# Gather tiles placed between the scatters of a mixture-of-experts kernel, and its last four index products run as one

## What was changed

The one-hot tiles `hot_b` and `hot_id` get a place for each of the 8 experts, so their reuse no longer waits, and `hot_a` gets two. On TensorE the index products of experts 2 and 3 run as one call, and those of experts 4 to 7 as one call between `fc2` of expert 0 and `fc1` of expert 1; before, 4 and 5 stood ahead of `fc2` of expert 0, and 6 and 7 between the halves of `fc2` of expert 1. VectorE's order follows. `gather` takes a list of tiles, and GpSimd issues 15 gather tiles before scatter 0 and the other 17 in small groups between the scatters. The last threshold round reads three columns instead of four.

```diff
--- before.py
+++ after.py
@@ -39,6 +39,7 @@
 ROUNDS = BITS // 2
 SQ = 2
 HOT = 4
+BATCH = 4
 WARM = 10
 RU = 6
 BW, AW = 32, K // 32
@@ -125,9 +126,9 @@
         iota_b = sb("iota_b", [P, BW, B], I16)
         iota_a = sb("iota_a", [P, AW, B], I16)
         token = sb("token", [P, B], F16)
-        hot_b = sb("hot_b", [P, HOT, BW, B], F16)
-        hot_a = sb("hot_a", [P, HOT, AW, B], F16)
-        hot_id = sb("hot_id", [P, HOT, AW, B], F16)
+        hot_b = sb("hot_b", [P, E, BW, B], F16)
+        hot_a = sb("hot_a", [P, 2, AW, B], F16)
+        hot_id = sb("hot_id", [P, E, AW, B], F16)
         idx = sb("idx", [P, E, KT], U32)
         w1t = sb("w1t", [P, 2, F])
         w2t = sb("w2t", [P, E, FC, D])
@@ -290,11 +291,12 @@
                 pool.tensor_tensor(pg[:, hs, ONE], var[:, hs], half[:, hs], ALU.pow).then_inc(rstd_ready, 1)
             pool.wait_ge(table_out, 16 * NC)
 
-            def gather(e):
-                pool.wait_ge(idx_ready, e + 1)
-                if e >= 3:
-                    pool.wait_ge(gathered[e % 2], ((e - 1) // 2) * (16 * KT))
-                for j in range(KT):
+            def gather(e, tiles):
+                if tiles[0] == 0:
+                    pool.wait_ge(idx_ready, e + 1)
+                    if e >= 3:
+                        pool.wait_ge(gathered[e % 2], ((e - 1) // 2) * (16 * KT))
+                for j in tiles:
                     pool.indirect_dma_start(zg[:, e, j, :], None, table,
                                             bass.IndirectOffsetOnAxis(ap=idx[:, e, j:j + 1], axis=0)
                                             ).then_inc(gathered[e % 2] if e else gathered_0[j // 2], 16)
@@ -310,13 +312,24 @@
                     pool.indirect_dma_start(out, bass.IndirectOffsetOnAxis(ap=idx[:, e, j:j + 1], axis=0),
                                             o[:, e, j, :], None, compute_op=ALU.add).then_inc(scattered, 16)
 
-            ahead = 4
-            for e in range(ahead):
-                gather(e)
-            for e in range(E):
+            for e in range(3):
+                gather(e, range(KT))
+            gather(3, range(0, 3))
+            scatter(0)
+            gather(3, range(3, 4))
+            gather(4, range(0, 3))
+            scatter(1)
+            gather(4, range(3, 4))
+            gather(5, range(0, 2))
+            scatter(2)
+            gather(5, range(2, 4))
+            gather(6, range(0, 1))
+            scatter(3)
+            gather(6, range(1, 4))
+            scatter(4)
+            gather(7, range(KT))
+            for e in range(5, E):
                 scatter(e)
-                if e + ahead < E:
-                    gather(e + ahead)
 
         @blk.scalar
         def _(act):
@@ -506,7 +519,8 @@
                                     ).then_inc(state_ready, 1)
                     dve.wait_ge(state_ready, r + 1)
                 dve.wait_ge(cnt_mm, r + 1)
-                dve.scalar_tensor_tensor(pick[:, 0, 0:4], ps_cnt[:, 0:4], K - 0.5, state[:, u, 0:4], ALU.is_ge, ALU.mult,
+                n = 4 if more else 3
+                dve.scalar_tensor_tensor(pick[:, 0, 0:n], ps_cnt[:, 0:n], K - 0.5, state[:, u, 0:n], ALU.is_ge, ALU.mult,
                                          accum_out=state[:, 1 - u, 0:1]).then_inc(low_ready, 1)
                 if more:
                     dve.scalar_tensor_tensor(pick[:, 1, :], ps_cnt[:, 1:6], K - 0.5, state[:, u, RW - 3:RW + 2], ALU.is_ge,
@@ -548,18 +562,21 @@
             slots(slice(0, 1))
             dve.wait_ge(iota_ready, 3)
 
+            def hot_digits(e):
+
+                dve.tensor_tensor(hot_a[:, e % 2], slot_a[:, e, None, :].to_broadcast([P, AW, B]), iota_a[:],
+                                  ALU.is_equal).then_inc(hot_dv, 1)
+                dve.tensor_tensor(hot_b[:, e], slot_b[:, e, None, :].to_broadcast([P, BW, B]), iota_b[:],
+                                  ALU.is_equal).then_inc(hot_ready, 1)
+
+            def hot_tokens(e):
+                dve.wait_ge(hot_dv, e + 1)
+                dve.tensor_tensor(hot_id[:, e], hot_a[:, e % 2], token[:, None, :].to_broadcast([P, AW, B]),
+                                  ALU.mult).then_inc(hot_ready, 1)
+
             def one_hots(e):
-
-                u = e % HOT
-                if e >= HOT:
-                    dve.wait_ge(idx_mm, e - HOT + 1)
-                dve.tensor_tensor(hot_a[:, u], slot_a[:, e, None, :].to_broadcast([P, AW, B]), iota_a[:],
-                                  ALU.is_equal).then_inc(hot_dv, 1)
-                dve.tensor_tensor(hot_b[:, u], slot_b[:, e, None, :].to_broadcast([P, BW, B]), iota_b[:],
-                                  ALU.is_equal).then_inc(hot_ready, 1)
-                dve.wait_ge(hot_dv, e + 1)
-                dve.tensor_tensor(hot_id[:, u], hot_a[:, u], token[:, None, :].to_broadcast([P, AW, B]),
-                                  ALU.mult).then_inc(hot_ready, 1)
+                hot_digits(e)
+                hot_tokens(e)
 
             def indices(e, at=0):
 
@@ -605,36 +622,35 @@
 
             one_hots(0)
             slots(slice(1, E))
+            hot_digits(1)
             indices(0)
-            one_hots(1)
+            hot_tokens(1)
             one_hots(2)
+            one_hots(3)
             indices(1)
-            one_hots(3)
+            one_hots(4)
+            norm(0, 0, first[0])
             indices(2)
-            norm(0, 0, first[0])
             affine(0, 0, first[0])
-            indices(3)
+            indices(3, AW)
             norm(0, 0, first[1])
             affine(0, 0, first[1])
-            one_hots(4)
             one_hots(5)
+            one_hots(6)
+            one_hots(7)
             norm(1, 1)
-            indices(4)
             affine(1, 1)
             dve.wait_ge(b2_in, 16)
             finish(0, 0)
             norm(2, 0)
-            indices(5)
             finish(0, 1)
+            for e in range(BATCH, E):
+                indices(e, (e - BATCH) * AW)
             affine(2, 0)
-            one_hots(6)
-            one_hots(7)
             norm(3, 1)
             finish(1, 0)
-            indices(6)
             finish(1, 1)
             affine(3, 1)
-            indices(7, AW)
 
             def expert(e, u):
                 norm(e + 2, u)
@@ -774,13 +790,13 @@
 
 
                 if e >= HOT:
-                    pe.wait_ge(idx_ready, e + n - HOT)
+                    pe.wait_ge(idx_ready, HOT)
                 pe.wait_ge(hot_ready, 2 * (e + n))
-                u, r = e % HOT, e % HOT * BW
+                r = e % HOT * BW
                 for t in range(B):
                     mm = pe.matmul(ps_idx[r:r + n * BW, 0:n * AW],
-                                   hot_b[:, u:u + n, :, t].rearrange("p e b -> p (e b)"),
-                                   hot_id[:, u:u + n, :, t].rearrange("p e a -> p (e a)"),
+                                   hot_b[:, e:e + n, :, t].rearrange("p e b -> p (e b)"),
+                                   hot_id[:, e:e + n, :, t].rearrange("p e a -> p (e a)"),
                                    start=(t == 0), stop=(t == B - 1))
                 mm.then_inc(idx_mm, n)
 
@@ -823,29 +839,24 @@
             compact(0)
             keep_warm(5, ps_f[FC - 1])
             compact(1)
-            keep_warm(3, ps_f[FC - 1])
-            compact(2)
-            keep_warm(3, ps_f[FC - 1])
-            compact(3)
+            keep_warm(2, ps_f[FC - 1])
+            compact(2, 2)
+            turn(0, 0, first[0])
             keep_warm(1, ps_f[FC - 1])
-            turn(0, 0, first[0])
-            keep_warm(2, ps_f[FC - 1])
             fc1(0, 0, early, first[0])
             turn(0, 0, first[1])
             fc1(0, 0, late, first[0])
             fc1(0, 0, range(FC), first[1])
-            compact(4)
-            compact(5)
             pe.wait_ge(w2_in, 16)
             fc2(0, 0, 0)
             turn(1, 1)
             fc2(0, 0, 1)
+            compact(BATCH, BATCH)
             fc1(1, 1, early)
             turn(2, 0)
             fc1(1, 1, late)
             fc1(2, 0, early)
             fc2(1, 1, 0)
-            compact(E - 2, 2)
             fc2(1, 1, 1)
             turn(3, 1)
```

## What the kernel has to compute

```python
# x: (32, 128, 128); itok_B_0_2: (32,), values 0 to 2; 8 experts, hidden size 512
def cond(hidden, W1, b1, v, prompt_type_ids):
    scores = einsum('bsa,a->bs', tanh(einsum('bsd,da->bsa', hidden, W1) + b1), v)
    mask = where(pt == 0, l <= j, where(pt == 1, l >= j, l != j))
    p = softmax(where(mask, scores[:, None, :], NEG_INF), axis=-1)
    return einsum('bjl,bld->bjd', p, hidden) / sum(mask, -1)[..., None]

def ffn(x, gate_w, ln_gamma, ln_beta, fc1s, b1s, fc2s, b2s):
    xf = x.reshape(-1, 128)                     # 4096 tokens
    k = 4096 // 8                               # 512 tokens for each expert
    scores = (tanh(xf @ gate_w.T) + 1.0) * 0.5
    vals, idx = top_k(scores.T, k)
    kept_w, flat_idx = vals.T, idx.T.reshape(-1)
    y = layernorm(xf[flat_idx].reshape(k, 8, 128), ln_gamma, ln_beta)
    h = gelu(einsum('knd,nfd->knf', y, fc1s) + b1s)
    o = (einsum('knf,ndf->knd', h, fc2s) + b2s) * kept_w[:, :, None]
    return xf.at[flat_idx].add(o.reshape(-1, 128)).reshape(x.shape)

out = x + ffn(cond(x, ...), ...)
```

## Where the time went without the edit

| what | value |
|---|---|
| measured time, median of 3 runs | 185.77 us |
| span of the profiled execution | 183.8 us |
| GpSimd (POOL) busy | 101.4 us, 55% |
| TensorE (PE) busy | 130.1 us, 71% |
| VectorE (DVE) busy | 90.4 us, 49% |
| ScalarE (ACT) busy | 50.8 us, 28% |
| scatter tiles, line 310 | 32, mean 1611 ns |
| gather tiles, line 298 | 32, mean 981 ns |
| warm-up products of TensorE, line 658 | 30, mean 529 ns |
| VectorE's wait ahead of expert 0's indices | 1.08 us |
| chain that ended last | POOL 31%, PE 30%, issue 19%, DVE 8% |

### One profiled run, no edit

The page is one execution under the profiler, slowest core; times in us unless marked ns, Lnnn a source line. Parts: engine busy times, 40 slices in busy tenths (PEclk is TensorE's granted clock), DMA queues, the critical chain, the costliest instruction groups (busy, mean ns, idle before and its releaser), DMA issues.

```text
span 183.8 us, 2748 instructions
## 1 busy us (share of the span) xinstructions
PE 130.1 (71%) x845; PEld 88.8 (48%) x845; DVE 90.4 (49%) x343; ACT 50.8 (28%) x135; POOL 101.4 (55%) x86
## 2 busy tenths in 40 slices
PE   7997989223258879999999999979299199900000
PEld 2242667211123546679849957747158148800000
DVE  1789975877877785381594165070250332210000
ACT  3020378288780000050071051423023032200000
POOL 4000076724015057776088788888887866676660
PEclk9999999955557955597899699999969969975555
DMA  3999945333702702214034254335234242414230
GB/s 98 392 309 327 439 170 187 122 108 90 156 0 76 174 17 65 61 48 122 0 36 75 49 98 49 106 31 105 50 34 102 45 38 22 42 15 38 19 33 9
DMA packets 21339, 18.19 MB, mean 99 GB/s; under 512 B 1744, under 2 KB 18512, under 8 KB 21200
## 3 DMA queue, kind: packets, MB, share of 16 engines
q1 hardware_dynamic: 15360, 13.57, 24.1%
q0 software_dynamic: 5632, 4.36, 17.6%
q10 hardware_dynamic: 336, 0.12, 0.3%
HBM read 11.59 MB, written 6.46 MB: 98 GB/s over the span
## 4 chain that ended last, share of the span: by engine, by line
POOL 31%; PE 30%; issue 19%; DVE 8%; DMA 4%; ACT 2%; ACTq 1%; POOLq 1%; DVEq 0%; SPq 0%
POOL out L310 23%; POOL zg L298 8%; PE pair L781 6%; PE quad L658 3%; PE quad L804 2%; DMA xTs<-in_xT 2%; PE quad L666 2%; PE pair L726 2%; PE bank L817 2%; DMA out<-xTs,idx 2%; ACT junk L362 2%; PE quad L726 2%; PE bank L712 1%; PE bank L714 1%; PE pair L751 1%
## 5 line engine op out<-in xcount | busy, mean ns | idle before, releaser
L310 POOL DMA_INDIRECT out<-xTs,idx x32 | 51.6, 1611 | 20.1 <-issue 8.5
L376 ACT ACTIVATE hT<-quad,pf 128x512 f32<-128x512 f32 x32 | 21.7, 688 | 81.1 <-PE quad L804 81.1
L298 POOL DMA_INDIRECT zg<-gather_table,idx x32 | 31.4, 981 | 17.5 <-issue 9.1
L817 PEld LDWEIGHTS bank<-w2t,hT 128*128 128x128 f32 x256 | 32.9, 208 | 3.4 <-issue 3.3
L817 PE MATMUL bank<-w2t,hT 128*128 128x128 f32 (+1 forms) x256 | 33.6, 293 | 0.0
L804 PE MATMUL quad<-yT,w1t 128*128 128x512 f32 (+1 forms) x72 | 32.8, 597 | 0.5 <-DVE yT L590 0.5
L278 POOL TENSOR_TENSOR res<-xa,pg 128x512 f32<-128x512 f32 x8 | 9.4, 1184 | 23.6 <-DVE pg L485 23.6
L804 PEld LDWEIGHTS quad<-yT,w1t 128*128 128x128 f32 x72 | 14.2, 213 | 13.5 <-issue 11.7
L582 DVE TENSOR_SCALAR zn<-zg 128x128 f32<-128x128 f32 (+1 forms) x32 | 9.8, 385 | 22.0 <-DMA zg<-gather_table,idx 21.7
L781 PEld LDWEIGHTS pair<-hot_id,hot_b 128*32 128x32 f16 (+1 forms) x224 | 14.7, 157 | 5.2 <-DVE hot_id L561 3.0
L781 PE MATMUL pair<-hot_id,hot_b 128*32 128x16 f16 (+1 forms) x224 | 15.3, 218 | 1.9 <-DVE hot_id L561 1.9
(11 more groups left out here) (132 smaller groups left out, 169.8 us busy)
## 6 DMA issues: line engine op xcount, KB each, us to landing
gather_table<-pg SPq DMA_DIRECT2D x4, 552.0 KB, 5.6
xTs<-in_xT SPq DMA_DIRECT2D x8, 256.0 KB, 5.2
xa<-in_x SPq DMA_DIRECT2D x4, 512.0 KB, 7.7
w1t<-in_fc1T SPq DMA_DIRECT2D x8, 256.0 KB, 3.2
w2t<-in_fc2T SPq DMA_DIRECT2D x1, 2048.0 KB, 10.2
out<-res SPq DMA_DIRECT2D x4, 512.0 KB, 3.4
b2t<-in_b2s SPq DMA_DIRECT2D x1, 512.0 KB, 11.0
zg<-gather_table,idx POOLq DMA_INDIRECT x32, 2.6
```

Source lines behind the costliest of these rows:

```text
L298: pool.indirect_dma_start(zg[:, e, j, :], None, table, bass.IndirectOffsetOnAxis(ap=idx[:, e, j:j + 1], axis=0)).then_inc(gathered[e % 2] ...
L310: pool.indirect_dma_start(out, bass.IndirectOffsetOnAxis(ap=idx[:, e, j:j + 1], axis=0), o[:, e, j, :], None, compute_op=ALU.add).then_inc ...
L376: act.activation(hT[:, u, c, :], ps_f[c], ACT.Gelu_apprx_tanh, bias=pf[:, bass.ds(e * FC + (B1S_ + c), 1)]).then_inc(gelu_ready, 1)
L817: mm = pe.matmul(ps_o[h][:, j * D:(j + 1) * D], hT[:, u, c, t * P:(t + 1) * P], w2t[:, bass.ds(e, 1), c, :].rearrange("p o d -> p (o d)"), ...
```

## Measured

Run time went up by 5.1%.

The changed kernel takes 195.34 us (median of 4 runs, 194.41 to 196.05) against 185.88 us before in the same runs: 9.5 us more, a ratio of 1.0507 with a 95% interval of 1.048 to 1.0534. It is slower.

A forecast was written before the change was run, and what follows sets the result against it. The prediction took GpSimd to set the pace from the first scatter on. Its terms summed as 185.8 - 4.9 + 12.9 + 1.25 - 1.6 = 193.4 us, with 190.0 to 196.5 us as the range.

The forecast's parts named there:

- GpSimd sets the pace from the first scatter on: GpSimd from the first scatter to the end: busy eight or nine tenths, scatter tiles 1.56 us, gather tiles 0.94 us.
- The front gets shorter: Before scatter 1: the 5.48 us wait ahead of scatter 0 shrinks, scatter 1 starts at 100.5 us, gaining 4.9 us.
- one step under it: Ahead of expert 1's output: four index products stand where two did, so scatter 1 was put at 100.5 us.
- New waits ahead of scatters 2 to 5: GpSimd waits for outputs held behind later experts' normalisation on VectorE: a 4.5 us path, new waits 12.9 us together.
- One more gather tile behind scatter 1: On GpSimd, one gather tile more falls behind scatter 1, adding 1.25 us.
- one wait fewer in the tail: In the tail one of three waits between scatters goes: 1.91 us less 0.30 us, kept to 1.6 us saved.
- the last two terms: One gather tile more behind scatter 1, adding 1.25 us, and one tail wait fewer, saving 1.6 us.
- The way to the other side: If gathers land early enough that VectorE never holds GpSimd back: near 180 us; chance of faster 0.05.

## Review

### Why the prediction was right

The prediction was 193.4 us with 190.0 to 196.5 us as its range, slower; the kernel took 195.34 us. The main cause of the loss is the order of the gather tiles together with the order of VectorE's stream. In that stream the normalisation of expert e + 2 stands ahead of the output of expert e. The change issues the last gather tile of expert e + 2 only after scatter e - 1, so scatter e waits for that tile's transfer and for VectorE's steps behind it. With the new gather order alone in the old kernel the time was 201.1 us, 15.4 us more than before; with the old gather order put back into the changed kernel it was 180.6 us; and with the new gather order kept, but the output placed ahead of the normalisation on VectorE, it was 182.5 us.

Point by point:

- **GpSimd sets the pace from the first scatter on.** Right, though its slices read seven or eight tenths there and not eight or nine. Its busy time is 101.4 us before and after, and the loss is idle time ahead of the scatters' first tiles.
- **The front gets shorter: scatter 1 at 100.5 us against 105.40 us, a gain of 4.9 us.** The size was near, at 99.88 us (5.5 us earlier), but one step under it failed. The prediction said that the index products of four experts, where two stood, would hold back expert 1's output. They ran as one run of 4.07 us, against 3.61 us for two experts before, and the wait that ended last was another one: for the fourth gather tile of expert 3, now behind scatter 0. VectorE waited 3.94 us for it, until 97.17 us, and had expert 1's output only after that:

```profile
97.17 1.12 DVE L599 TENSOR_SCALAR zn<-zg 128x128 f32<-128x128 f32 x4 [3.94 <-DMA zg<-gather_table,idx]
98.21 0.42 DVE L616 TENSOR_TENSOR osum<-bank,b2t 128x256 f32<-128x256 f32 x1
98.66 0.42 DVE L619 TENSOR_TENSOR xTs<-osum,zg 128x256 f32<-128x256 f32 x1
```

Scatter 1 waited 0.9 us beyond the usual 0.30 us. With the old gather order put back, VectorE took expert 1's result 1.99 us after TensorE had begun its second layer (95.14 to 97.13 us); in the changed kernel that layer began at 95.59 us, so I estimate that TensorE alone would have cost 0.3 us of the 0.9 us and the gather tile cost the other 0.6 us. That the gain came out near 4.9 us is in part luck. Scatter 0 started at 86.30 us and not near 85.5 us, and the forecast put 15.0 us between scatters 0 and 1, where it took 13.6 us. Within these, scatter 0's third tile took 1.57 us, where it took 2.62 us before, and the forecast had no term for that. With the old gather order put back, scatter 1 had no wait over 0.30 us.
- **New waits ahead of scatters 2 to 5, by how many gather tiles are left to fill 4.5 us: 1.6, 2.9, 4.2 and 4.2 us.** The mechanism was right and the size too small. Beyond the 0.30 us between any two tiles the waits were 2.2, 3.8, 4.8 and 4.8 us, together 15.6 us against 12.9 us. The mis-sized term is the step from VectorE's output to GpSimd's next issue, put at 0.35 us. For scatter 5 it took 162.42 - (161.19 + 0.42) = 0.81 us, and 0.80 or 0.81 us for scatters 2 to 4, which is 1.8 us over four scatters. It could have been read before: 91.64 - (90.37 + 0.42) = 0.85 us ahead of scatter 0. The rows of VectorE, before the change and after it:

```profile
90.37 0.42 DVE L602 TENSOR_TENSOR xTs<-osum,zg 128x256 f32<-128x256 f32 x1
```

```profile
161.19 0.42 DVE L619 TENSOR_TENSOR xTs<-osum,zg 128x256 f32 x1 [0.35 <-DVE osum L616]
```

Most of the other 0.9 us is two smaller terms. VectorE's steps from the normalisation to the output, put at 2.32 us, took 2.67 us for scatter 3 and 2.32 to 2.42 us for the others. The transfer, put at 1.83 us from the end of the gather instruction to the normalisation, measured 1.86 to 1.93 us.
- **One more gather tile behind scatter 1 (1.25 us), one wait fewer in the tail (1.6 us).** Right: three waits for the scatter before (1.91, 2.10, 2.11 us) became two (2.03, 2.12 us).
- **The sum.** With the measured start of scatter 1 and the measured new waits, and the last two terms as forecast, it is 185.9 - 5.5 + 15.6 + 1.25 - 1.6 = 195.6 us, against 195.34 us. The forecast was 1.9 us too low: new waits 2.7 us too small and a gain in front 0.6 us too small went opposite ways.
- **The way to the other side, near 180 us, if VectorE never holds GpSimd back.** It did not happen here, but the number was sound: with the old gather order put back, where VectorE held GpSimd back nowhere from scatter 0 on, it was 180.6 us; with VectorE's output moved ahead of the normalisation it was 182.5 us.

The Trainium skill bears on the transfer in the page "DMA: Bandwidth & Descriptors", section "Anatomy of one DMA — SWDGE (gpsimd) path": a DMA from GpSimd has a fixed cost of about 2.0 us, most of it completion rather than setup. The trace has a time of that order: from the start of the gather instruction to landing the chain of the changed kernel shows 2.58 us for one tile of 128 rows, 1.02 us of it the instruction itself. How the rest divides into moving the rows and completion no run here shows. Single tiles did not land faster than groups of four: from the end of the last gather instruction to the normalisation it took 1.86 to 1.93 us after the change and 1.83 to 1.85 us before. So this stretch has to be covered by other work, and the changed order left less work to cover it.

### What to carry to other kernels

When a producer's pieces are spread out to fill gaps, look up what the consumer waits for: a count that only the last piece completes moves with the last piece. Then read the consumer's stream as a queue, on every engine that the data pass. A wait for rows that nobody needs yet blocks everything behind it, and here the output of expert e needed none of the rows of expert e + 2. The gap to cover is the whole way round, from the end of the last gather instruction over landing, normalisation, output and release to the next issue (about 5 us here), and each engine crossing in it should be priced from a row that shows that crossing.

### What the runs showed of the hardware that was not expected

**Stationary columns and load time.** The weight loads of the index products in the changed kernel, from the list of groups by form (busy us, mean ns):

```profile
L797 PEld LDWEIGHTS pair<-hot_id,hot_b 128*128 128x128 f16 x32 | 3.9, 148 | 0.0
...
L797 PEld LDWEIGHTS pair<-hot_id,hot_b 128*32 128x32 f16 x64 | 3.8, 150 | 2.0 <-DVE hot_id L574 2.0
...
L797 PEld LDWEIGHTS pair<-hot_id,hot_b 128*64 128x64 f16 x32 | 3.6, 203 | 0.8 <-DVE hot_id L574 0.8
```

Loading 128 columns of float16 took 148 ns, less than the 203 ns for 64 columns and as much as the 150 ns for 32. The clock is not the reason. The 64 columns were loaded at a granted clock of 0.50 here (1.2 GHz, 69.0 to 72.6 us) and of 1.00 in the kernel before (2.4 GHz, 98.2 to 102.0 us), and took 203 ns in both; the 32 columns took 150 ns at 0.50 and at 1.00. The 128 columns were loaded at 0.95. The row of the kernel before:

```profile
L781 PEld LDWEIGHTS pair<-hot_id,hot_b 128*64 128x64 f16 x32 | 3.6, 203 | 0.1
```

So four experts' products together cost about half of what the one-by-one price gives (4.07 us against 7.2 us), while two together cost no less than two apart (3.73 and 3.61 us, or 3.72 and 3.61 us, both at 1.00, in the kernel before). The Trainium skill, "TensorE: Matmul & The Clock Gate", section "Weight-path perf modes — Fast Weight Load (FWL) and DoubleRow", says that a faster weight load is on when there are 128 weight columns that are not float32. The rows agree with it. What the batch is worth in the kernel's time is not shown, as no run took it apart. With the old gather order put back, the profile's chain does lead through it (84.12 us, 3.91 us), but it joins GpSimd at a tile that followed the one before by the usual 0.30 us, so the batch did not hold GpSimd up there.

**GpSimd's instruction beside VectorE's.** In the kernel before, and again with the new gather order alone, scatter 0's third tile took 2.6 us instead of 1.56 us. The timelines of GpSimd and then of VectorE with the new gather order alone:

```profile
95.95 2.63 POOL L311 DMA_INDIRECT out<-xTs,idx  x1 [0.30 <-issue]
98.89 1.56 POOL L311 DMA_INDIRECT out<-xTs,idx  x1 [0.30 <-issue]
```

```profile
95.45 0.42 DVE L573 TENSOR_TENSOR hot_id<-hot_a,token 128x512 f16<-128x512 f16 x1
95.79 0.42 DVE L568 TENSOR_TENSOR hot_a<-slot_a,iota_a 128x512 f16<-128x512 int16 x1
96.12 0.68 DVE L570 TENSOR_TENSOR hot_b<-slot_b,iota_b 128x1024 f16<-128x1024 int16 x1
96.73 0.42 DVE L573 TENSOR_TENSOR hot_id<-hot_a,token 128x512 f16<-128x512 f16 x1
```

The long tile lies beside one-hot products with two SBUF inputs. Where these were made earlier, as in the changed kernel, scatter 0's third tile took 1.57 us. Gather tiles beside such products in the kernel before took 0.94 to 1.26 us (the three that started at 78.62, 79.87 and 81.44 us: 0.94, 1.26 and 0.97 us), where most gather tiles took 0.94 us. The Trainium skill, "SBUF — State Buffer", section "Who interferes with whom", describes a port pair shared by the two engines and held for a whole instruction, and counts Vector instructions with two SBUF inputs among those that contend with a GpSimd instruction that reads SBUF. The same section says that in a probe this kind of Vector instruction, `tensor_tensor`, did not stall a DMA. So the 1.1 us would fit the one and not the other; no run moved the one-hots alone, and what is shown is a coincidence in time and not a cause.

**Landing after a scatter.** The tile behind scatter 0 ended at 93.90 + 1.02 us and its rows were taken 2.25 us later in the whole change; with expert 7's tiles moved, the same step took 3.06 us (94.51 + 1.02 to 98.59 us), where the last gather tiles ahead of scatters 2 to 5 of the whole change took 1.86 to 1.93 us. With the output ahead of the normalisation it took 3.01 us, and with the new gather order alone in the old kernel 1.61 us. Scatter 1 began at 99.88 us in the whole change and at 101.30 us with expert 7's tiles moved; what lengthens the landing stays open.
